# Inverse roots of a last graph stage: logarithm and exponential on ScalarE with a Newton step on VectorE, in place of a power on GpSimd

## The chip, the cores and the metric

The kernel runs on one core of a Trainium2 chip. The metric is device time in microseconds for one launch, the median of several runs. Engines are named as in the profile: PE (TensorE matrix engine) and PEld (its weight loads), DVE (VectorE), ACT (ScalarE), POOL (GpSimd), SP (SyncE, which only issues transfers here). TensorE's clock has two levels, 1.2 and 2.4 GHz; the profile shows the granted share of the full one.

## The reference

Four layers run one after the other on a graph with 50,000 nodes of 128 features and 12,500 edges, sorted by target node. After each layer the node rows are added to the layer's output and normalized. The change touches only the last layer and its normalization:

```
q = x @ Wq + bq;  k = x @ Wk + bk;  v = x @ Wv + bv
logits = sum(q[dst] * k[src], -1) / sqrt(128)
m = segment_max(logits, dst);  p = exp(logits - m[dst])
alpha = p / segment_sum(p, dst)[dst]
L3 = segment_sum(alpha[:, None] * v[src], dst) + x @ Wskip + bskip
y = x + L3
out = (y - mean(y)) / sqrt(var(y) + 1e-05)        # per row of 128
```

## The kernel before

The program is written engine by engine: each engine has its own instruction stream, in an order written out by hand, and the streams meet only through semaphores. The last stage treats only rows that have incoming edges, since the others were finished in the stage before. It works on 25 tiles of 512 edges (4 groups of 128 rows, `R = 4`), in a software pipeline of 28 steps. `Step3(s)` says which tile is where: in step s an engine does `first` for tile g = s, `soft` for tile m = s-1, `back` for tile b = s-2 and `out` for tile o = s-3; `fetch` gathers tile s+6.

What each engine does in one step of the stage, in this order (lines are those of the kernel before):

- **PE** (L994): turns the source rows of tile g (L999); brings the weighted sums and the denominators of tile b back to rows (pG, and L1005 into pT2), for which it waits for the second of DVE's scans on that tile; turns the target rows of g (L1009), for which ACT must have copied the source rows out of pT1; then the products for q (L1012), k (L1014) and the skip term with its bias (helper lines L980, L982). After DVE's product q*k it sums that over the features (L1020) and computes v (L1022).
- **ACT** (L1212): copies the source rows (L1217) and the target rows (L1220) out of pT1; two exponentials for tile m (L1224, L1226); q with its bias (L1230); the copy of the skip term to `base4` (L1233), which waits for L982; the normalized rows of tile o (L1239, four instructions); the penalty for "new segment" (L1244); the scaled logits (L1247), which DVE's next step begins with.
- **DVE** (L1662): for tile o the product -mean*root (`sm`, L1667); for tile m the running segment maximum (scan, L1674) and the differences from it (L1676 to L1680); for tile b the reciprocal, the sum with the skip term, the row statistics and, last, variance + 1e-5 into `vin2` or `vin3` (L1703); for tile g the product q*k (L1708); for tile m the product with v and two scans (L1713, L1718, L1720).
- **POOL** (L764): the power -0.5 of 128x4 variances of tile b (helper at L609, called at L769); four indirect gathers for tile s+6 (helper at L612); four indirect scatters of finished rows of tile o to the output (L781). Each gather and scatter moves 128 rows of 512 bytes.

The roots are made in step s of tile b and are used by DVE at the head of step s+1 and by ACT in step s+1. `r3`, `vin2`/`vin3` and the statistics are double-buffered by tile. A `Steps` object gives several signals of one engine one semaphore, which is why a wait can carry the name of another signal of its chain.

Of the kernel before, what the change touches and what calls it, by code (L numbers as in the profile page):

```python
# [20 lines left out]
ALU = mybir.AluOpType  # L21
ACT = mybir.ActivationFunctionType

P = 128
# [4 lines left out]
R = 4  # L29
# [133 lines left out]
def build(nc, a):  # L163
    ctx = ExitStack()
    with ctx:
        def sb(name, shape, dt=F32):
            return ctx.enter_context(nc.sbuf_tensor(name, shape, dt))
# [4 lines left out]
        def sem(name):  # L172
            return ctx.enter_context(nc.semaphore(name))
# [4 lines left out]
        def f(t):  # L178
            return t.rearrange("p r d -> p (r d)")
# [60 lines left out]
        st = sb("st", [P, 2, 16, 6])  # L240
# [5 lines left out]
        vin2, vin3 = sb("vin2", [P, R]), sb("vin3", [P, R])  # L246
# [3 lines left out]
        r3 = sb("r3", [P, 2, R])  # L250
        sm = sb("sm", [P, 8, R])
        keys = at[:].rearrange("p b r d -> p b (r d)").bitcast(I32)
        sums_at = sb("sums_at", [P, 2, R], I32)
        spare_i = sb("spare_i", [P, R], I32)
        cov = sb("cov", [P, D + 1])
        covE = sb("covE", [P, D + 1])
        bn = sb("bn", [P, 12])
# [55 lines left out]
        def ge(eng, s, v):  # L313

            if not (isinstance(v, int) and v <= 0):
                eng.wait_ge(s, v)
# [102 lines left out]
        def l3_put(o):  # L419

            return e_got[o % 3], E_GOT[o % 3] + 16 * R * (o // 3 + 1)

        l3 = Steps("l3_", "ts td mq mk mm ml mv", "tn", "xs xd q base pen l", "c p", "qk",
                   "m e1 e2 lm num nsc den", "rc z st ag vr", "nm", "pw", "out")
        l3_carry = sem("l3_carry")
        rows_got = [sem("rows_got%d" % k) for k in range(GATHERED)]

# [158 lines left out]
        def _(pool):  # L586
# [21 lines left out]
            def inverse_root(out, in_):  # L608
                return POOL.tensor_tensor(out, in_, mhalf[:, 0:in_.shape[-1]], ALU.pow)  # L609
# [146 lines left out]
            def l3_gather(g):  # L756
                s, _ = l3_got(g)
                for r in range(R):
                    gather(xin6[g % GATHERED][:, r, :], xC, news_i[:, g * R + r:g * R + r + 1], s)
# [2 lines left out]
                l3_gather(g)  # L762

            def l3_step(q):  # L764
                if q.back is not None:
                    b = q.back
                    pool.wait_ge(l3["vr"], l3.at("vr", b + 1))
                    ge(pool, l3["out"], b - 1)
                    inverse_root(r3[:, b % 2, :], (vin2, vin3)[b % 2][:]).then_inc(l3["pw"], 1)  # L769
                if q.fetch is not None:  # L770
                    pool.wait_ge(l3["ts"], l3.at("ts", q.fetch - GATHERED + 1))
                    l3_gather(q.fetch)
                if q.out is not None:
                    o = q.out
                    pool.wait_ge(l3["out"], o + 1)
                    if o == 0:
                        for k in range(3):
                            pool.wait_ge(c_ost[k], XST[k])
                    s, _ = l3_put(o)
                    for r in range(R):  # L780
                        POOL.indirect_dma_start(  # L781
                            a["out"], bass.IndirectOffsetOnAxis(ap=skip_or_dst[:, o * R + r:o * R + r + 1], axis=0),
                            rows3[o % 3][:, r, :], None, bounds_check=N - 1, oob_is_err=False).then_inc(s, 16)

            for s in range(STEPS3):
                l3_step(Step3(s))
# [242 lines left out]
        def _(act):  # L1029
            A = nc.scalar  # L1030
# [179 lines left out]
                act.wait_ge(c_xst[k], XST[k])  # L1210

            def l3_step(q):  # L1212
                g, m, o = q.first, q.soft, q.out
                if g is not None:
                    act.wait_ge(l3["ts"], l3.at("ts", g + 1))
                    ge(act, l3["mv"], l3.at("mv", g - 1))
                    A.copy(f(srcT2[g % 2]), pT1[:]).then_inc(l3["xs"], 1)  # L1217
                    act.wait_ge(l3["td"], l3.at("td", g + 1))
                    ge(act, l3["mm"], l3.at("mm", g))
                    A.copy(f(dstT), pT1[:]).then_inc(l3["xd"], 1)  # L1220
                if m is not None:
                    act.wait_ge(l3["e2"], l3.at("e2", m + 1))
                    ge(act, l3["den"], l3.at("den", m))
                    A.activation(f(fade_e), f(fade), ACT.Exp).then_inc(l3["c"], 1)  # L1224
                    act.wait_ge(l3["lm"], l3.at("lm", m + 1))
                    A.activation(f(gain_e), f(gain), ACT.Exp).then_inc(l3["p"], 1)  # L1226
                if g is not None:
                    act.wait_ge(l3["mq"], l3.at("mq", g + 1))
                    ge(act, l3["qk"], g)
                    A.activation(f(q_row), pm1[:], ACT.Identity, bias=col["bq"]).then_inc(l3["q"], 1)  # L1230
                    act.wait_ge(l3["mm"], l3.at("mm", g + 1))
                    ge(act, l3["z"], l3.at("z", g - 3))
                    A.copy(f(base4[g % 4]), pm4[:]).then_inc(l3["base"], 1)  # L1233
                if o is not None:
                    act.wait_ge(l3["nm"], o + 1)
                    if o >= 3:
                        act.wait_ge(*l3_put(o - 3))
                    for r in range(R):
                        last = A.activation(rows3[o % 3][:, r, :], zz3[o % 3][:, r, :], ACT.Identity,  # L1239
                                            scale=r3[:, o % 2, r:r + 1], bias=sm[:, 6 + o % 2, r:r + 1])  # L1240
                    last.then_inc(l3["out"], 1)
                if g is not None:
                    ge(act, l3["e1"], l3.at("e1", g - 1))
                    A.activation(f(pen2[g % 2]), keep[:, g * G:g * G + G], ACT.Identity, bias=mbig[:], scale=BIG).then_inc(l3["pen"], 1)  # L1244
                    act.wait_ge(l3["ml"], l3.at("ml", g + 1))
                    ge(act, l3["lm"], l3.at("lm", g))
                    A.activation(f(logit), pm3[1][:], ACT.Identity, scale=SM_SCALE).then_inc(l3["l"], 1)  # L1247

            for s in range(STEPS3):
                l3_step(Step3(s))  # L1250
# [3 lines left out]
        def _(dve):  # L1254
            V = nc.vector
# [21 lines left out]
                                   op0=ALU.mult, op1=ALU.add).then_inc(setup_dve, 1)  # L1277
# [384 lines left out]
            def l3_step(q):  # L1662
                g, m, b, o = q.first, q.soft, q.back, q.out
                if o is not None:
                    dve.wait_ge(l3["pw"], o + 1)
                    ge(dve, l3["out"], o - 1)
                    V.scalar_tensor_tensor(out=sm[:, 6 + o % 2, :], in0=mv[:, o % 2, :, 0], scalar=-1.0, in1=r3[:, o % 2, :],  # L1667
                                           op0=ALU.mult, op1=ALU.mult).then_inc(l3["nm"], 1)
                if m is not None:
# [13 lines left out]
                if b is not None:  # L1683
                    dve.wait_ge(l3["tn"], b + 1)
                    V.reciprocal(sm[:, 5, :], pT2[:, 0:R]).then_inc(l3["rc"], 1)
                    dve.wait_ge(l3["rc"], l3.at("rc", b + 1))
                    dve.wait_ge(l3["base"], l3.at("base", b + 1))
                    ge(dve, l3["out"], b - 2)
                    for r in range(R):
                        last = V.scalar_tensor_tensor(out=zz3[b % 3][:, r, :], in0=pG[:, r * D:(r + 1) * D], scalar=sm[:, 5, r:r + 1],  # L1690
                                                      in1=base4[b % 4][:, r, :], op0=ALU.mult, op1=ALU.add)
                    last.then_inc(l3["z"], 1)
                    dve.wait_ge(l3["z"], l3.at("z", b + 1))
                    for r in range(R):
                        last = V.bn_stats(stt[:, b % 2, r, :], zz3[b % 3][:, r, :])
                    last.then_inc(l3["st"], 1)
                    dve.wait_ge(l3["st"], l3.at("st", b + 1))
                    for r in range(R):
                        last = V.bn_aggr(mv[:, b % 2, r, :], stt[:, b % 2, r, :])
                    last.then_inc(l3["ag"], 1)  # L1700
                    dve.wait_ge(l3["ag"], l3.at("ag", b + 1))
                    ge(dve, l3["pw"], b - 1)
                    V.tensor_scalar((vin2, vin3)[b % 2][:], mv[:, b % 2, :, 1], LN_EPS, None, ALU.add).then_inc(l3["vr"], 1)  # L1703
                if g is not None:
                    dve.wait_ge(l3["mk"], l3.at("mk", g + 1))
# [3 lines left out]
                                           op0=ALU.add, op1=ALU.mult).then_inc(l3["qk"], 1)  # L1709
                if m is not None:  # L1710
# [3 lines left out]
                                           op0=ALU.add, op1=ALU.mult).then_inc(l3["num"], 1)  # L1714
# [8 lines left out]
            for s in range(STEPS3):  # L1723
                l3_step(Step3(s))
# [27 lines left out]
```

## Time and profile before

| | |
|---|---|
| median of 3 runs | 2600.45 us (2598.53 to 2601.58) |
| the profiled execution's own time | 2598.2 us |
| its span, first to last instruction | 2596.5 us |
| mean granted TensorE clock | 0.927 |
| busy over the whole span | PE 85%, DVE 82%, POOL 76%, ACT 69% |

The last stage is the last 310 us or so of the span. One row of a timeline is: start in us from the start of the span, duration in us, engine, line, operation, output<-input, count, and in brackets the engine's idle time before it and what ended it. In the view by stretches each pair is busy time and count of instructions, then the mean granted clock as a share of the full one.

### The profile page before, as it was taken

What the parts mean: (1) busy time and instruction counts of PE and PEld (TensorE: products, weight loads), DVE (VectorE), ACT (ScalarE), POOL (GpSimd) and SP (SyncE); (2) the same over time, 40 slices, a digit from 0 to 9 for tenths busy, and PEclk for the clock granted to TensorE, in tenths of its full rate; (3) what the DMA queues carried; (4) which work ended last, traced back from release to release, by engine and by line L of the source; (5) the groups of instructions that cost most, each with busy time, mean ns of one, the idle gap of its engine ahead of it and who ended that gap; (6) DMA issues with size and microseconds to landing.
All of it is one profiled execution on the core that took longest, in us unless ns stands there. A gap on an engine that the chain in (4) does not pass through costs nothing. (4 is left out here: it accounts for less than half of the span.)

```text
span 2596.5 us, 45332 instructions
## 1 busy us (share of the span) xinstructions
PE 2196.4 (85%) x12335; PEld 1579.7 (61%) x12335; DVE 2136.5 (82%) x7960; ACT 1803.0 (69%) x3724; POOL 1967.3 (76%) x1511
## 2 busy tenths in 40 slices
PE   3999999999999999999971366565899999688884
PEld 1777777777777777777761355442566776444442
DVE  3888888888888888888872599867899999868886
ACT  2888888888888887554531377763599999745453
POOL 5888888878888888477773477858877885478875
PEclk9999999999999999999985688877999999988887
DMA  3444433322222221133337766634556666411110
GB/s 74 101 113 113 124 104 90 94 66 71 63 72 64 71 65 55 36 44 43 48 41 206 212 197 194 203 96 130 171 193 212 223 222 203 146 44 36 40 37 25
DMA packets 289700, 281.77 MB, mean 109 GB/s; under 512 B 52606, under 2 KB 201454, under 8 KB 289449
## 3 DMA queue, kind: packets, MB, share of 16 engines
q1 hardware_dynamic: 246249, 234.17, 28.9%
q0 software_dynamic: 43200, 44.70, 9.5%
q8 instruction: 103, 1.69, 0.3%
q14 instruction: 148, 1.21, 0.2%
HBM read 137.89 MB, written 142.34 MB: 108 GB/s over the span
## 5 line engine op out<-in xcount | busy, mean ns | idle before, releaser
L609 POOL TENSOR_TENSOR rn<-chv,mhalf 128x4 f32<-128x4 f32 (+2 forms) x368 | 734.9, 2005 | 271.2 <-DVE chv L1381 100.7
L835 PEld LDWEIGHTS pm<-Wf,gT 128*128 128x128 f32 x3936 | 468.3, 192 | 57.8 <-issue 57.8
L835 PE MATMUL pm<-Wf,gT 128*128 128x128 f32 x3936 | 479.3, 275 | 0.0
L829 PE MATMUL pm3a<-w_n,Wf 128*128 128x512 f32 x492 | 260.6, 611 | 3.1 <-ACT w_n L1085 2.8
L829 PE MATMUL pm3b<-w_n,Wf 128*128 128x512 f32 x492 | 252.2, 594 | 0.0
L1049 ACT ACTIVATE gT<-pm3a,bf1c 128x512 f32<-128x512 f32 x246 | 167.2, 680 | 90.3 <-PE pm3a L829 90.3
L1049 ACT ACTIVATE gT<-pm3b,bf1c 128x512 f32<-128x512 f32 x246 | 167.9, 683 | 13.9 <-PE pm3b L829 5.6
L1053 ACT ACTIVATE oB<-ub,ynm 128x128 f32<-128x128 f32 x392 | 170.5, 486 | 0.0
L794 PE MATMUL pT<-ident,w_xh 128*128 128x128 f32 x932 | 142.8, 276 | 27.8 <-ACT w_xh L1079 14.4
L829 PEld LDWEIGHTS pm3b<-w_n,Wf 128*128 128x128 f32 x492 | 93.0, 190 | 118.9 <-issue 85.8
L794 PEld LDWEIGHTS pT<-ident,w_xh 128*128 128x128 f32 x932 | 112.4, 143 | 83.8 <-issue 64.4
L1079 ACT ACTIVATE w_xh<-xin,rn 128x128 f32<-128x128 f32 x264 | 108.8, 482 | 66.1 <-DVE rn L1434 59.8
L1085 ACT ACTIVATE w_n<-pT,cols 128x512 f32<-128x512 f32 x123 | 94.3, 767 | 74.0 <-PE pT L794 73.7
L1294 DVE BATCH_NORM_STATS2 st<-ub 128x6 f32<-128x128 f32 x652 | 141.6, 279 | 4.3
L1402 DVE TENSOR_SCALAR w_xh<-w_x,rn 128x128 f32<-128x128 f32 x492 | 137.3, 342 | 4.7 <-DVE rn L1396 0.3
L1294 DVE BATCH_NORM_STATS2 st<-w_x 128x6 f32<-128x128 f32 x616 | 134.2, 281 | 4.5
L612 POOL DMA_INDIRECT gr<-in_x_dram,src_i x100 | 98.8, 988 | 48.1 <-DVE src_i L1288 24.8
L800 PE MATMUL pm<-Wg,w_r 128*128 128x128 f32 x984 | 131.7, 277 | 2.4 <-ACT w_r L1073 2.3
L612 POOL DMA_INDIRECT news_i<-newest,src_i x100 | 110.8, 1108 | 23.9 <-issue 23.7
L1360 DVE TENSOR_TENSOR ub<-pm,s2b 128x512 f32<-128x512 f32 x123 | 84.6, 688 | 50.1 <-PE pm L835 50.0
L800 PEld LDWEIGHTS pm<-Wg,w_r 128*128 128x128 f32 x984 | 120.5, 193 | 6.0 <-ACT w_r L1073 5.9
L630 POOL DMA_INDIRECT newest<-pos_i,skip_or_dst x100 | 102.1, 1021 | 24.4 <-issue 24.4
(340 smaller groups left out, 6153.1 us busy)
## 6 DMA issues: line engine op xcount, KB each, us to landing
table_y<-oB SPq DMA_DIRECT2D x97, 256.0 KB
xin<-in_x_dram SPq DMA_DIRECT2D x66, 256.0 KB
table_c<-oA SPq DMA_DIRECT2D x65, 256.0 KB, 2.5
out_dram<-s2b SPq DMA_DIRECT2D x65, 256.0 KB
table_y<-X SPq DMA_DIRECT2D x51, 256.0 KB, 3.7
gT<-table_y SPq DMA_DIRECT2D x38, 256.0 KB, 4.5
xin<-table_b SPq DMA_DIRECT2D x34, 256.0 KB, 3.0
table_b<-s2b SPq DMA_DIRECT2D x33, 256.0 KB
```

Source lines behind the costliest of these rows:

```text
L609: return POOL.tensor_tensor(out, in_, mhalf[:, 0:in_.shape[-1]], ALU.pow)
L612: POOL.indirect_dma_start(dst, None, table, bass.IndirectOffsetOnAxis(ap=index, axis=0)).then_inc(s, 16)
L630: POOL.indirect_dma_start(newest, bass.IndirectOffsetOnAxis(ap=skip_or_dst[:, t:t + 1], axis=0), pos_i[:, t:t + 1], None, bounds_check=N - ...
L794: mm = pe.transpose(out[:, r * P:(r + 1) * P], src(r), ident[:])
L800: mm = pe.matmul(out[:, r * D:(r + 1) * D], lhs[:, r, :], rhs, start=True, stop=True)
L829: pe.matmul(pm3[c % 2][:], Wf1[:, c * P:(c + 1) * P], f(w["n2"][:]), start=True, stop=True).then_inc(mm3_done, 1)
L835: mm = pe.matmul(pm4[:, r * D:(r + 1) * D], gT[:, c, r * P:(r + 1) * P], Wf2[:, c, :], start=(c == 0 and r == 0), stop=(c == 3), skip_grou ...
L1049: A.activation(gT[:, c, :], pm3[c % 2][:], ACT.Gelu, bias=bf1c[:, c:c + 1]).then_inc(gelu_made, 1)
L1053: return A.activation(oB[:, ou % 2, r, :], ub[:, ou % 2, r, :], ACT.Identity, scale=ynm[:, (s - 1) % 2, 0, r:r + 1], bias=ynm[:, (s - 1) % ...
L1079: last = A.activation(w["xh1"][:, r, :], x[:, r, :], ACT.Identity, scale=rn[:, b, 0, 4 + r:5 + r], bias=rn[:, b, 1, 4 + r:5 + r])
L1294: last = V.bn_stats(to[:, r, :], src(r))
L1402: last = V.tensor_scalar(w["xh2"][:, r, :], w["x1"][:, r, :], rn[:, b, 0, 12 + r:13 + r], rn[:, b, 1, 12 + r:13 + r], ALU.mult, ALU.add)
```

## The change

The power on POOL goes. ACT takes the logarithm of the variances and then the exponential of -0.5 times that, which gives a seed y; DVE refines it by y*(1.5 - 0.5*v*y*y) in three small instructions, ahead of the product `sm`. ACT's two instructions stand behind the `base4` copy and ahead of the normalized rows of tile o.

```diff
+        logs, seeds, newton = (sb(n, [P, 2, R]) for n in ("logs", "seeds", "newton"))
...
-                   "m e1 e2 lm num nsc den", "rc z st ag vr", "nm", "pw", "out")
+                   "m e1 e2 lm num nsc den", "rc z st ag vr", "n1 n2 n3 nm", "ln pw", "out")
...  POOL
-                if q.back is not None:
-                    b = q.back
-                    pool.wait_ge(l3["vr"], l3.at("vr", b + 1))
-                    ge(pool, l3["out"], b - 1)
-                    inverse_root(r3[:, b % 2, :], (vin2, vin3)[b % 2][:]).then_inc(l3["pw"], 1)
...  ACT
+                if b is not None:
+                    act.wait_ge(l3["vr"], l3.at("vr", b + 1))
+                    ge(act, l3["n1"], l3.at("n1", b - 1))
+                    A.activation(logs[:, b % 2, :], (vin2, vin3)[b % 2][:], ACT.Ln).then_inc(l3["ln"], 1)
+                    act.wait_ge(l3["ln"], l3.at("ln", b + 1))
+                    A.activation(seeds[:, b % 2, :], logs[:, b % 2, :], ACT.Exp, scale=-0.5).then_inc(l3["pw"], 1)
                 if o is not None:
-                    act.wait_ge(l3["nm"], o + 1)
+                    act.wait_ge(l3["nm"], l3.at("nm", o + 1))
...  DVE
-                    dve.wait_ge(l3["pw"], o + 1)
+                    seed, v = seeds[:, o % 2, :], (vin2, vin3)[o % 2][:]
+                    dve.wait_ge(l3["pw"], l3.at("pw", o + 1))
                     ge(dve, l3["out"], o - 1)
+                    V.tensor_tensor(newton[:, 0, :], seed, seed, ALU.mult).then_inc(l3["n1"], 1)
+                    dve.wait_ge(l3["n1"], l3.at("n1", o + 1))
+                    V.scalar_tensor_tensor(out=newton[:, 1, :], in0=newton[:, 0, :], scalar=-0.5, in1=v,
+                                           op0=ALU.mult, op1=ALU.mult).then_inc(l3["n2"], 1)
+                    dve.wait_ge(l3["n2"], l3.at("n2", o + 1))
+                    V.scalar_tensor_tensor(out=r3[:, o % 2, :], in0=newton[:, 1, :], scalar=1.5, in1=seed,
+                                           op0=ALU.add, op1=ALU.mult).then_inc(l3["n3"], 1)
+                    dve.wait_ge(l3["n3"], l3.at("n3", o + 1))
```

ACT's stream in one step of the last stage, before, from the copy of the skip term to the logits (H holds most of the stage's small arrays):

```order
L1233 COPY H<-pm 128x512 [waits l3_rc,l3_ts]
L1239 ACTIVATE oA<-ub,sm,r 128x128 [waits e_got1,l3_nm]
L1239 ACTIVATE oA<-ub,sm,r 128x128 x3
L1244 ACTIVATE H<-keep,mbig 128x512 [waits l3_m]
L1247 ACTIVATE H<-pm3b 128x512 [waits l3_m,l3_ts]
```

The same place in the changed program:

```order
L1229 COPY H<-pm 128x512 [waits l3_rc,l3_ts]
L1233 ACT_TABLE_LOAD [waits l3_n1]
L1233 ACTIVATE logs<-vin 128x4 [waits l3_rc]
L1235 ACT_TABLE_LOAD
L1235 ACTIVATE seeds<-logs 128x4 [waits l3_ln]
L1241 ACTIVATE w_xb<-w_xhs,sm,r 128x128 [waits e_got2,l3_n1]
L1241 ACTIVATE w_xb<-w_xhs,sm,r 128x128 x3
L1246 ACTIVATE H<-keep,mbig 128x512 [waits l3_m]
L1249 ACTIVATE H<-pm3b 128x512 [waits l3_m,l3_ts]
```

Besides the two small ACTIVATE instructions there are two table loads, one ahead of each, in each of the 25 steps that have a tile b. The compiler puts them there; no line of the diff names them. The first load waits for l3_n1, a signal from a step before; the wait for the variances (l3_rc) is on the logarithm behind it.

DVE's stream at the head of a step, in the changed program (before, the row `sm<-mv,r` stood there alone and waited for l3_pw):

```order
L1670 TENSOR_TENSOR newton<-seeds 128x4 [waits l3_out,l3_ln]
L1672 SCALAR_TENSOR_TENSOR newton<-newton,vin 128x4 [waits l3_n1]
L1675 SCALAR_TENSOR_TENSOR r<-newton,seeds 128x4 [waits l3_n1]
L1678 SCALAR_TENSOR_TENSOR sm<-mv,r 128x4 [waits l3_n1]
L1685 SCALAR_TENSOR_TENSOR s2b<-H,s2b 128x512 [waits l3_m,l3_carry,l3_xs]
```

Each of the four small instructions waits for the one ahead of it; the scan s2b behind them waits for ACT's logits (l3_xs).

## Rows read from the trace of the kernel before

**Rows 1.** Busy time by stretch of the last stage.
```profile
core 0: us, PE busy (x) PEld busy (x) DVE busy (x) ACT busy (x) POOL busy (x), PEclk, DMA share, GB/s
2341.44:2512.30 170.86, 140.93 (x531) 78.24 (x530) 139.22 (x331) 86.81 (x168) 138.11 (x126) 0.86 0.14 40
2512.30:2563.17 50.87, 42.65 (x184) 23.65 (x182) 48.89 (x120) 29.91 (x60) 26.79 (x26) 1.00 0.07 24
```

**Rows 2.** Who waited for whom, 2341.44 to 2512.30: us in total, times, longest.
```profile
DVE sm L1667 <- POOL r L609: 28.8, 15, 2.0
```

**Rows 3.** Timeline of POOL, first and last instructions of one step.
```profile
2486.73 1.06 POOL L609 TENSOR_TENSOR r<-vin,mhalf 128x4 f32<-128x4 f32 x1
2487.98 1.02 POOL L612 DMA_INDIRECT gr<-table_c,news_i  x1 [0.19 <-issue]
...
2497.96 0.98 POOL L781 DMA_INDIRECT out_dram<-w_xb,skip_or_dst  x1 [0.30 <-issue]
```

**Rows 4.** Timeline of DVE, the segment-maximum scans of tiles 2 and 24.
```profile
2310.04 1.30 DVE L1674 TENSOR_TENSOR_SCAN s2b<-H,s2b 128x512 f32<-128x512 f32 x1
...
2563.17 1.28 DVE L1674 TENSOR_TENSOR_SCAN s2b<-H,s2b 128x512 f32<-128x512 f32 x1
```

**Rows 5.** Timeline of all engines, one round from skip copy to skip copy.
```profile
2549.92 0.58 ACT L1233 COPY H<-pm 128x512 f32<-128x512 f32 x1 [2.31 <-PE pm L982]
...
2550.40 1.65 ACT L1239 ACTIVATE w_xb<-w_xhs,sm,r 128x128 f32<-128x128 f32 x4
...
2552.56 0.57 ACT L1247 ACTIVATE H<-pm3b 128x512 f32<-128x512 f32 x1
2552.65 0.14 DVE L1667 SCALAR_TENSOR_TENSOR sm<-mv,r 128x4 f32<-128x4 f32 x1
...
2553.04 0.56 ACT L1217 COPY H<-pT 128x512 f32<-128x512 f32 x1
2553.17 1.28 DVE L1674 TENSOR_TENSOR_SCAN s2b<-H,s2b 128x512 f32<-128x512 f32 x1 [0.38 <-ACT H L1247]
...
2554.35 0.66 PE L794 MATMUL pT<-ident,X 128*128 128x128 f32 x4
...
2555.05 0.58 ACT L1220 COPY H<-pT 128x512 f32<-128x512 f32 x1 [1.44 <-PE pT L794]
...
2555.69 1.12 PE L1012 MATMUL pm<-H,Wq 128*128 128x512 f32 x2 [0.68 <-ACT H L1220]
...
2559.18 0.17 DVE L1703 TENSOR_SCALAR vin<-mv 128x4 f32<-128x4 f32 x1
...
2559.85 0.58 ACT L1233 COPY H<-pm 128x512 f32<-128x512 f32 x1 [2.10 <-PE pm L982]
```

**Rows 6.** Timeline of ACT around the one table load of this stage.
```profile
2290.26 0.59 ACT L1220 COPY H<-pT 128x512 f32<-128x512 f32 x1 [0.75 <-PE pT L794]
2290.86 1.28 ACT L1224 ACT_TABLE_LOAD   x1
2292.15 0.63 ACT L1224 ACTIVATE H<-H 128x512 f32<-128x512 f32 x1
```

**Rows 7.** Groups by line and form, whole span: the smallest instruction on ACT.
```profile
L1156 ACT ACTIVATION_READ_ACCUMULATOR H<-pm 128x1 f32 x25 | 4.7, 190 | 0.0
```

**Rows 8.** Timeline of ACT, skip copy of tile 2, the first step with a tile b.
```profile
2306.52 0.59 ACT L1233 COPY H<-pm 128x512 f32<-128x512 f32 x1 [3.42 <-PE pm L982]
```

**Rows 9.** Timeline of all engines, end of the stage: last variances, first scatter behind them.
```profile
2578.13 0.17 DVE L1703 TENSOR_SCALAR vin<-mv 128x4 f32<-128x4 f32 x1
...
2579.61 1.03 POOL L781 DMA_INDIRECT out_dram<-w_xb,skip_or_dst  x1 [0.20 <-issue]
```

**Rows 10.** Timeline of all engines, PE's leg in a step at the lower clock.
```profile
2451.99 2.07 PE L1012 MATMUL pm<-H,Wq 128*128 128x512 f32 x2 [0.67 <-ACT H L1220]
...
2459.81 0.58 ACT L1233 COPY H<-pm 128x512 f32<-128x512 f32 x1 [3.74 <-PE pm L982]
```

More of the change, by code:

```diff
@@ L1212, in l3_step @@
             def l3_step(q):
-                g, m, o = q.first, q.soft, q.out
+                g, m, b, o = q.first, q.soft, q.back, q.out
                 if g is not None:
@@ L1701, in l3_step @@
                     dve.wait_ge(l3["ag"], l3.at("ag", b + 1))
-                    ge(dve, l3["pw"], b - 1)
+                    ge(dve, l3["pw"], l3.at("pw", b - 1))
                     V.tensor_scalar((vin2, vin3)[b % 2][:], mv[:, b % 2, :, 1], LN_EPS, None, ALU.add).then_inc(l3["vr"], 1)
```

## The prediction

> **What bounds the stage now.** The page's shares of the whole span say little here, since only the last 310 us are touched. I read the stage in this order: the scans of the segment maximum, one a tile, as the stage's beat; busy time by stretch; who waited for whom; then single steps of the timeline. From tile 2 to tile 24 the scans take 2563.17 - 2310.04 = 253.1 us [rows 4], 22 intervals of 11.5 us on average. They are of two kinds, and I cut the stretches at scan starts. From 2341.44 to 2512.30 there are 14 intervals, 170.86 / 14 = 12.20 us each; from 2512.30 to 2563.17 there are 5, of 10.17 us [rows 1]. The first three, up to 2341.44, take 10.5 us each.
>
> In the long stretch DVE waits for the root from POOL at every step, 28.8 us over 15 waits [rows 2]. POOL is late because it is full, not because the power is slow: one step of it runs from the power at 2486.73 over four gathers and four scatters to 2498.94 [rows 3], 12.2 us without a wait; the power and the pause behind it are 1.25 us of that. Behind 2512.30 no gathers are left, POOL has air, and the beat is set by DVE with 48.9 us busy of 50.9 [rows 1].
>
> A third ring matters for this change, though it binds nowhere today: ACT copies the skip term, writes the finished rows and the logits, copies the turned source rows; PE turns the target rows; ACT copies those; PE computes q, k and the skip term; ACT copies the skip term again. One round is 2559.85 - 2549.92 = 9.93 us. It has slack at one place: the copy of the source rows ends at 2553.60 and PE's turn starts only at 2554.35, as PE is on other work [rows 5]. A hand-over from ACT to PE takes 0.06 us (2555.63 to 2555.69), so 0.69 is slack and the ring itself needs 9.24 us.
>
> **What goes.** 25 powers of 1.06 us with their pause leave POOL. Its round becomes 12.2 - 1.25 = 10.95 us, plus the 0.30 us pause that a gather has behind a scatter: 11.25. DVE's wait for POOL goes. If nothing came in its place, the 14 long intervals would fall by 0.95 us each, 13 us in all.
>
> **What comes on DVE.** Three instructions of 128x4, each held by the one before. The nearest row is sm with 0.14 [rows 5], up to 0.17 for vin; with a hand-over some 0.2 us each, 0.6 us a step. Where DVE sets the beat this would cost 0.6 x 8 intervals = 5 us. I cost it at nothing, since the next paragraph makes DVE wait for the logits for longer than that; without that cover the 5 us come back.
>
> **What comes on ACT.** The diff shows two small instructions, but the order of the changed program shows four, with a table load ahead of each. The stage has one load now, 1.28 us long. It starts 0.01 us behind the copy ahead of it and the exponential starts 0.01 us behind the load [rows 6]: a load costs its length and the overlap of some 0.1 us that neighbours otherwise have (the next instruction starts 0.48 us after the start of a 0.58 us copy [rows 5]). The trace has no ACTIVATE on 128x4. Its bounds are 0.19 us, the smallest instruction on ACT [rows 7], and 0.63 for 128x512 [rows 6]; I take 0.25, near the lower, as it has next to no elements. So ACT's addition is 2 x 1.28 + 2 x 0.25 + 0.1 = 3.16 us a step (3.0 to 3.9 by the bounds).
>
> The Trainium skill ("ScalarE: Activation LUTs", What ACT_TABLE_LOAD costs) puts a switch of set at 1283 ns for the load and about 1380 ns of drain. The trace agrees with the first figure and has no room for the second between the copy's end at 2290.85 and the exponential's start at 2292.15. By the page's whole figure the addition would be 5.8 us a step.
>
> **Where it lies.** The four instructions stand between the skip copy and the finished rows, inside the third ring. The variances are no cover and no brake: they are ready 2559.35 - 2553.17 = 6.2 us after a scan's start [rows 5]. In the new rhythm the logits end just before a scan's start (T), the source copy ends at T + 0.5, PE's turn at T + 1.2, the target copy at T + 1.8, and the skip copy starts 2559.85 - 2555.69 = 4.16 us after PE's q product starts: at T + 6.0, ending at T + 6.6. The first load needs no variances and ends at T + 7.9. So all 3.16 us lie on the ring: 9.24 + 3.16 = 12.40 us a round at full clock. That is more than POOL's 11.25 and DVE's 10.0 + 0.6 to 0.8, so this ring sets the beat in every step, the 8 short ones too. ACT is 51% busy in the long stretch [rows 1], which gives no hint of it.
>
> **The sum at full clock**, against the profiled execution:
> - 22 intervals of 12.40 are 272.8 us, against 253.1: +19.7.
> - The first step with a tile b: its skip copy ends at 2307.11 [rows 8]. Behind it come 3.1 us of new work, 0.6 for the penalty and 0.6 for the logits; the scan of tile 2 starts at 2311.4 instead of 2310.04: +1.4.
> - The end: the last variances are ready at 2578.30 and POOL's last eight scatters start at 2579.61, held behind the power in its stream [rows 9]. In the changed program the rows of tile 23 stand behind the last logarithm, load and exponential on ACT, so they start 0.25 + 1.28 + 0.25 = 1.8 us after the variances and end 1.65 us later, at 2581.8 on the old clock: scatters 2.3 us later. +2.3.
> - Together +23.4 us.
>
> **The clock.** In the long stretch the granted clock is 0.86, so some 28% of the time is at 1.2 GHz; in the short one it is 1.00 [rows 1]. At the lower level the leg from the q product to the skip copy is 2459.81 - 2451.99 = 7.82 us [rows 10] instead of 4.16. Today the 3.66 us more are hidden, for POOL's round is longer; on the new ring they count in full. PE's work a step does not change and its share of a 12.4 us beat is as in the long stretch, so I expect the same 0.86 throughout. A leg of 4.8 us (turn, q, k, skip) at a mean of 0.86 takes 5.6: +0.8 a step. Bounds: nothing, if the low stretches fall on the sums and v as several do today, and 1.8 a step, if every second leg is hit. I take 0.6, as part of the low time falls on other work: 22 x 0.6 = 13 us (0 to 40).
>
> Forecast: 23.4 + 13 = +36 us, 2598.2 + 36 = 2634 for a profiled execution. The median of the runs shown is 2.25 us above that execution, so 2636.5. At one clock end it is 2624, at the other 2664.
>
> **Rivals.**
> - **The loads cost nothing** (faster). If a load ended at once, for instance because the table is already held, ACT's addition would be 0.6 us and its ring 9.8. Then POOL's 11.25 binds in 14 intervals and DVE's 10.8 to 11.0 in 8: 157.5 + 87 = 245 us, 8 less than now, and 2592. For it: ACT has half its time free. Against it: the order lists the loads, and the one in this stage takes its 1.28 us [rows 6]. It decides by the pair of loads: below 1.5 us in place of 2.56 the change gains or breaks even. The Trainium skill (same page, Table sets: the hidden batching unit) says that ln and then exp need one load, as one set has both; by that rule this rival would hold. The changed order has two loads a step instead.
> - **A switch costs twice its load**, because ACT must run dry around it. Then 2 x 1.28 more a step, 22 x 2.56 = 56 us, 2693. Against it are the gaps of 0.01 us on both sides of the load [rows 6]; for it only that this is one load, behind which no small instruction stood. By the drain figure cited above it would be 22 x 2.76 = 61 us and 2698.
> - **The clock falls in every leg**: 22 x 3.66 = 81 us on top of 23.4, 2705. For it: the idle time of PE moves from ahead of the sums to ahead of the turn, where the leg begins. Against it: a low stretch comes about every second step today, at nearly the same load.
>
> **How the numbers follow.** Forecast 0.80; loads for nothing 0.05; double switch 0.04; clock in every leg 0.05; something between that ends near today's time 0.03, or just above it 0.03. A measurement of this kernel tells 0.2%, 5.2 us, from no change. The forecast and the two slower rivals lie far above that: slower 0.92, same 0.03, faster 0.05. The range 2615 to 2665 holds the forecast with both ends of its clock term, and below it room for ACT work that is a little shorter than taken; the two slow rivals and the fast one stay outside.
>
> **What would show it.** Right: 50 more table loads of 1.28 us, two in each step with a tile b; scans 12.4 us apart at full clock and 15 to 16 where the leg is slow, in the last intervals too; DVE idle ahead of the scan, released by ACT's logits, for 1 us or more; no wait of DVE for a root; POOL idle ahead of the scatters. Wrong: an interval under 12 us in the long stretch, gaps of over 1 us around a load, variances that come later than the first load's end, or DVE waiting for the seeds ahead of the Newton step.

## The result, and the profile after

The changed kernel takes 2650.13 us (median of 4 runs, 2647.83 to 2651.26) against 2600.31 for the kernel before: ratio 1.0194, 95% interval 1.0181 to 1.0207, so 49.8 us or 1.9% slower. Forecast was 2636.5 with a range of 2615 to 2665 and "slower" at 0.92. The profiled execution has a span of 2645.8 us, 49.3 more than before.

First the last stage by stretches: from the scan of tile 2 to that of tile 24, and from there to the end (the columns of rows 1).

```profile
2304.63:2609.78 305.15, 225.91 (x832) 120.30 (x832) 228.83 (x583) 199.95 (x352) 171.49 (x156) 0.85 0.10 30
2609.78:2645.80 36.02, 2.91 (x12) 2.49 (x12) 12.95 (x43) 11.80 (x22) 15.59 (x16) 0.52 0.07 23
```

The 22 intervals take 305.2 us instead of 253.1 [rows 4], 13.87 each. No engine is fuller for it but ACT, and ACT is only 66% busy: the stage is bound by a ring of engines that wait for each other. The waits of the regular part, 2349.67 to 2609.78, show the ring (who waited <- for whom, us in total, times, longest):

```profile
ACT H L1229 <- PE pm L978: 52.5, 19, 2.9
...
PE pT L790 <- ACT H L1213: 47.6, 19, 3.0
DVE s2b L1685 <- ACT H L1249: 35.7, 19, 1.9
...
DVE newton L1670 <- ACT seeds L1235: 20.2, 19, 1.6
```

In every step of this stretch ACT waits for PE's skip product, PE's turn of the target rows waits for ACT's copy, and DVE's scan waits 1.9 us for ACT's logits. The wait for POOL's root [rows 2] is gone. In its place DVE waits for the seeds in every step, 20.2 us in all, but this wait ends before the one for the logits and costs nothing of its own: the scan behind the Newton step still waits. One round in the timeline of the changed kernel:

```profile
2473.12 0.56 ACT L1213 COPY H<-pT 128x512 f32<-128x512 f32 x1
2473.25 1.28 DVE L1685 TENSOR_TENSOR_SCAN s2b<-H,s2b 128x512 f32<-128x512 f32 x1 [1.88 <-ACT H L1249]
...
2473.74 0.66 PE L790 MATMUL pT<-ident,X 128*128 128x128 f32 x4 [2.43 <-ACT H L1213]
...
2475.07 2.08 PE L1008 MATMUL pm<-H,Wq 128*128 128x512 f32 x2 [0.68 <-ACT H L1216]
...
2476.94 1.51 PE L1010 MATMUL pm<-H,Wk 128*128 128x512 f32 x2
...
2478.37 1.12 PE L976 MATMUL pm<-bsr,ones 1*128 1x512 f32 x2
...
2480.62 0.59 ACT L1229 COPY H<-pm 128x512 f32<-128x512 f32 x1 [2.75 <-PE pm L978]
...
2481.22 1.28 ACT L1233 ACT_TABLE_LOAD   x1
...
2482.52 0.21 ACT L1233 ACTIVATE logs<-vin 128x4 f32<-128x4 f32 x1
2482.74 1.28 ACT L1235 ACT_TABLE_LOAD   x1
...
2484.04 0.20 ACT L1235 ACTIVATE seeds<-logs 128x4 f32<-128x4 f32 x1
2484.15 1.63 ACT L1241 ACTIVATE oA<-ub,sm,r 128x128 f32<-128x128 f32 x4
...
2486.91 1.28 DVE L1685 TENSOR_TENSOR_SCAN s2b<-H,s2b 128x512 f32<-128x512 f32 x1 [1.88 <-ACT H L1249]
```

The two loads lie bare on the ring, each 1.28 us with 0.01 to 0.02 us on either side. The round takes 13.65 us (2473.25 to 2486.91). The leg from the q product to the skip copy is 5.55 us here, against 4.16 [rows 5], because the q product runs at 1.2 GHz (2.08 us instead of 1.12) and the k product partly (1.51 instead of 1.02). Take that away and the round is 13.65 - 1.39 = 12.26 us. The intervals between the scans, worked out from their start times (us, tile 0 to 24):

```
before  9.46 12.36 10.07 10.39 10.94 12.22 12.15 12.23 12.16 12.20 12.16 12.22 12.14 12.58 12.07 12.20 12.16 12.22 12.15 10.08 10.40 10.00 10.39 10.00
after   9.18 11.94 15.20 15.93 13.91 14.23 13.71 13.69 13.67 13.66 13.65 13.66 13.66 13.65 13.66 13.65 13.65 13.65 13.65 13.66 13.65 13.65 13.66 13.65
```

The low stretch is not now and then, as before, but in nearly every step at the same place: the q product takes over 1.5 us for 3 of tiles 1 to 24 in the kernel before, and for 21 of them in the changed kernel.

### The profile page after: what moved, and what is told of

Read it like the earlier page. It is cut to its first block, busy times and chain, and to the rows that moved or that the text cites. A ratio compares the mean times of both kernels' runs of the same rounds, so it can differ in the third digit from the quotient of the medians.

```text
span 2645.8 us, 45482 instructions
## 1 busy us (share of the span) xinstructions
PE 2210.8 (84%) x12335; PEld 1584.1 (60%) x12335; DVE 2148.2 (81%) x8035; ACT 1875.9 (71%) x3824; POOL 1944.8 (74%) x1486
## 4 chain that ended last, share of the span: by engine, by line
DVE 16%; issue 9%; POOL 9%; PE 7%; ACT 6%; DMA 2%; SPq 1%; POOLq 0%; DVEq 0%; ACTq 0%
DVE st L1296 6%; POOL rn L610 4%; DVE oA L1608 2%; POOL newd_i L613 2%; PE pm L1008 2%; POOL gr L613 2%; PE pm L1010 1%; ACT L1233 1%; DVE w_xb L1608 1%; PE pm L978 1%; PE pm L976 1%; DVE w_f L1616 1%; POOL w_hraw L613 1%; DVE ub L1622 1%; PE pT L790 1%
## 5 line engine op out<-in xcount | busy, mean ns | idle before, releaser
L777 POOL DMA_INDIRECT out_dram<-oA,skip_or_dst x68 | 71.5, 1052 | 84.7 <-ACT oA L1241 66.6
```

## The experiments

Each ran with the kernel before on the same chip. The medians of before lie between 2599.99 and 2602.02. The stages ahead of the last do the same work in all (where a table set is named by hand, their own table load moves to the start of the program), yet the first scan of the last stage starts anywhere from 2283.5 (the changed kernel) to 2289.4 us (e4) of the span; single kernels should be compared by their intervals where less than 6 us matters.

**e1, the loads taken out.** A table set that has both functions is put in place by hand, once ahead of the stage.

```diff
             A = nc.scalar
+            A.preload_act_table_set("gelu_and_others")
...
+            A.preload_act_table_set("natural_log_exp_and_others")
+
             def l3_step(q):
```

> The changed kernel with the table of natural_log_exp_and_others put in place once ahead of the last stage (and the one for the gelu once at the start), so that no step loads a table. If the two loads a step are the cost, as the ring account says: ACT's addition falls from 3.0 to 0.4 us a step, the ring to 9.7 us, POOL's eight transfers (11.25 us a step) set the beat while it gathers and DVE (10.8) behind that; 2590 to 2594 us, a little faster than before. If the cost is the place of the logarithm and exponential in ACT's stream, or the Newton step on DVE, the beat stays above 12.2 us and the time above 2600.

2583.63 us, ratio 0.9936 (0.9920 to 0.9953): 66 us under the changed kernel, 17 under the kernel before, and 6 under the lower end of what was expected. The intervals are 10.55 to 10.64 in most steps and 11.76 in three. ACT in one step of e1, where the stage's busy time from tile 2 to 24 is the row behind:

```profile
2445.33 0.59 ACT L1232 COPY H<-pm 128x512 f32<-128x512 f32 x1 [1.94 <-PE pm L978]
...
2445.81 0.21 ACT L1236 ACTIVATE logs<-vin 128x4 f32<-128x4 f32 x1
2446.05 0.20 ACT L1238 ACTIVATE seeds<-logs 128x4 f32<-128x4 f32 x1
2446.16 1.64 ACT L1244 ACTIVATE oA<-ub,sm,r 128x128 f32<-128x128 f32 x4
```

```profile
2308.04:2546.30 238.26, 198.83 (x837) 110.00 (x835) 225.75 (x584) 140.66 (x307) 184.59 (x155) 0.96 0.14 38
```

So the loads are the loss, and without them the change is a small gain. DVE, 95% busy with the Newton step, sets the beat. POOL does not, and this is not because it keeps up. ACT's rows and the first scatter of the same tile, for tile 0 and for tile 15:

```profile
2316.81 1.63 ACT L1244 ACTIVATE oA<-ub,sm,r 128x128 f32<-128x128 f32 x4
...
2321.90 1.29 POOL L777 DMA_INDIRECT out_dram<-oA,skip_or_dst  x1 [0.31 <-issue]
...
2477.95 1.63 ACT L1244 ACTIVATE oA<-ub,sm,r 128x128 f32<-128x128 f32 x4
...
2502.88 1.02 POOL L777 DMA_INDIRECT out_dram<-oA,skip_or_dst  x1 [0.30 <-issue]
```

While it gathers, POOL needs (2502.88 - 2321.90) / 15 = 12.07 us a step, with pauses of 0.3 us only, against DVE's mean of 10.8. It falls behind, from 3.5 us after the rows to 23.3 us, and catches up once the gathers are done. No engine waits for it meanwhile: the gathers are six tiles ahead and the finished rows have three buffers. What tied DVE to POOL's round in the kernel before was the root, which stood in POOL's queue and was needed in the very next step.

**e2, ACT's addition alone.** The power on POOL stays and is used; ACT's logarithm and exponential only cost time.

```diff
+                if b is not None:
+                    act.wait_ge(l3["vr"], l3.at("vr", b + 1))
+                    A.activation(logs[:, b % 2, :], (vin2, vin3)[b % 2][:], ACT.Ln)
+                    A.activation(seeds[:, b % 2, :], mhalf[:, 0:R], ACT.Exp, scale=-0.5)
```

> The kernel before, power on POOL kept and used, with an idle logarithm and exponential of 128x4 added on ACT at the changed kernel's place, each with its table load; their results go nowhere. If ACT's ring is the whole cost: the same 13.65 us a step as the changed kernel and 2648 to 2654 us. If part of the cost comes from the Newton step or from DVE waiting for seeds: clearly less, 2620 to 2640. If the removed power had hidden a gain that the change collects: more than the changed kernel by up to 13 us, 2655 to 2665.

2650.47 us, ratio 1.0193 (1.0176 to 1.0210), intervals of 13.65 to 13.70 from the ninth on: the changed kernel's beat, and its median within 0.4 us. While the loads are there, POOL's relief and the Newton step weigh nothing.

**e3, the same work in another place.** The block with `Ln` and `Exp` is moved up, between q and the skip copy.

```diff
-                    act.wait_ge(l3["mm"], l3.at("mm", g + 1))
-                    ge(act, l3["z"], l3.at("z", g - 3))
-                    A.copy(f(base4[g % 4]), pm4[:]).then_inc(l3["base"], 1)
                 if b is not None:
                     act.wait_ge(l3["vr"], l3.at("vr", b + 1))
...
+                if g is not None:
+                    act.wait_ge(l3["mm"], l3.at("mm", g + 1))
+                    ge(act, l3["z"], l3.at("z", g - 3))
+                    A.copy(f(base4[g % 4]), pm4[:]).then_inc(l3["base"], 1)
```

> The changed kernel with the two loads, logarithm and exponential moved ahead of the copy of the skip term on ACT, where ACT waits for PE (2.75 us a step in the changed kernel). The first load then lies in that wait. Ring account: the way from a scan over the variances (6.2 us) to the next logits is 6.2 + 0.2 + 1.3 + 0.2 + 0.5 + 1.55 + 0.6 + 0.6 = 11.2 us and no longer runs through PE's leg at the lower clock; beat 11.2 to 12.0, total 2592 to 2615. If the loads cost wherever they stand (ACT as a full engine): no change from 2650.

2591.59 us, ratio 0.9971 (0.9959 to 0.9982), with all 50 loads in place. The intervals are 11.02 to 11.18 from tile 2 on. ACT in one step of e3:

```profile
2446.73 0.67 ACT L1226 ACTIVATE H<-pm,cols 128x512 f32<-128x512 f32 x1
2447.41 1.28 ACT L1230 ACT_TABLE_LOAD   x1
2449.01 0.21 ACT L1230 ACTIVATE logs<-vin 128x4 f32<-128x4 f32 x1 [0.32 <-DVE vin L1715]
2449.24 1.28 ACT L1232 ACT_TABLE_LOAD   x1
2450.53 0.21 ACT L1232 ACTIVATE seeds<-logs 128x4 f32<-128x4 f32 x1
2450.64 0.57 ACT L1236 COPY H<-pm 128x512 f32<-128x512 f32 x1
```

The first load is over 0.32 us before the variances come, and the skip copy no longer waits for PE at all. PE's leg has slack, so a low clock in it costs nothing: the granted clock of the stage is 0.93, and no interval is long. The loads are not free here either; with the same order and no loads (e10, below) the time is 8.6 us less.

**e4 and e7, PE kept busy.** Products whose results go nowhere fill PE's wait ahead of the turn, four in e4 and eight in e7.

```diff
                     mm.then_inc(l3["tn"], 1)
+                    if g is not None:
+                        for _ in range(4):
+                            pe.matmul(pm2[:, 0:D], ident[:], Wg1[:], start=True, stop=True)
```

> The changed kernel with four idle 128x128 products (1.1 us at full clock) on PE behind the transposed denominators, where PE waits 2.4 us a step for ACT's copy; results go to a bank that is overwritten later. If the 1.4 us a step beyond the ring at full clock (12.26) come from the clock falling in that wait: the clock stays up in most steps, the beat falls to about 12.3 to 12.6 us, and the total to 2618 to 2630. If the ring is just longer than counted, or the idle time is not what lowers the clock: 2650 or more, up to 20 us more if the filler itself lies on the ring at the lower clock.

> As e4 with eight idle products (2.2 us at full clock), which fill PE's wait wholly. If idle time ahead of the leg lowers the clock: no low stretch in the leg any more. The filler then ends 14.0 us after a scan's start and delays the turn; beat 12.9 us in every step, total about 2628 to 2632. If the clock falls all the same, the filler doubles on the ring: 15 to 17 us a step and over 2670.

e4: 2641.79 us, ratio 1.0161 (1.0144 to 1.0178). Fourteen of its 24 intervals are 12.26 or 12.27 us, the ring at full clock as worked out above; but four are 16.39 or more, 4.13 over it, with the whole leg at 1.2 GHz, and a few lie between. One interval of either kind, with its granted clock of 1.00 and 0.58:

```profile
2324.07:2336.33 12.26, 9.85 (x48) 5.81 (x47) 10.35 (x27) 9.05 (x17) 9.02 (x9) 1.00 0.10 25
2336.33:2352.72 16.39, 15.71 (x50) 8.77 (x50) 10.41 (x26) 9.17 (x17) 9.00 (x9) 0.58 0.09 24
```

e7 (one run, 2646.04): intervals from 12.26 to 15.17, mean 13.57 over tiles 2 to 24; both of its expectations miss. It says less about the leg than e4, since its filler can lie on the ring itself. In the interval of 14.55 us from 2347.94, q runs at full clock; what is slow is the filler, which holds up the turn (ACT's copy ends at 2348.38):

```profile
2347.25 3.51 PE L1005 MATMUL pm<-Wg,ident 128*128 128x128 f32 x16
2350.55 0.82 PE L790 MATMUL pT<-ident,X 128*128 128x128 f32 x4
2352.05 1.12 PE L1011 MATMUL pm<-H,Wq 128*128 128x512 f32 x2 [0.68 <-ACT H L1219]
```

Four products lower the number of legs hit and do not end them; eight do no better. e4 gains 8 us where 20 to 32 were expected. That the 1.39 us are the clock's is shown; that idle time ahead of the turn alone brings it down is not.

**e5 and e6, one load and three.** e1 with loads put back by hand at the place of the first: the diff is e6's, and e5 has only the last of the three lines.

```diff
+                    A.preload_act_table_set("natural_log")
+                    A.preload_act_table_set("exp_and_others")
+                    A.preload_act_table_set("natural_log_exp_and_others")
                     act.wait_ge(l3["vr"], l3.at("vr", b + 1))
```

> As e1, with one table load a step put back in by hand at the place of the first (the same set again). Ring account: 12.26 - 1.28 = 10.98 us a step at full clock; where a low stretch falls into the leg, longer. Beat 11.0 to 11.8, total 2592 to 2608. If the price of loads were not their length but the change of set, it would stay at the 10.6 and 2584 of e1.

> As e1, with three table loads a step by hand, of three different sets. Ring at full clock 13.54 us. If each leg pays for a low stretch as in the changed kernel: 14.9 us a step, total near 2678. If the beat is held at 13.65 us by the clock's own rhythm, as 20 equal intervals in the changed kernel hint: 13.65 again and about 2650, the third load for nothing. If whole legs fall to the lower clock: 17.2 us, 2725.

e5: 2631.19 us, ratio 1.0124 (1.0104 to 1.0143). Its set never changes, and yet the load costs, far over the 2592 to 2608 expected. Three intervals are 10.98 us, as worked out, but the mean from tile 2 to 24 is 13.13, with a granted clock of 0.77. e6: 2719.13 us, ratio 1.0457 (1.0439 to 1.0474), most intervals 17.68 us, which is 4.14 over the 13.54 worked out for full clock, the rest about 16.0. Windows of both, tile 2 to 24:

```profile
2306.23:2595.06 288.83, 242.80 (x841) 129.01 (x840) 228.51 (x583) 172.48 (x330) 173.72 (x155) 0.77 0.11 32
```

```profile
2311.19:2685.16 373.97, 277.36 (x832) 147.34 (x832) 229.23 (x583) 229.88 (x374) 168.89 (x153) 0.66 0.08 24
```

So a load's own time adds up as counted, 1.28 us each: intervals of 10.98 and 12.26 are measured for one load and two, and 13.54 for three is worked out, as no interval of e6 is at full clock. The clock's part does not follow the number of loads: 2.1 us a step with one, 1.4 to 1.6 with two, 3.5 with three (373.97 / 22 - 13.54). It is also the larger part of the loss. The mean step is 10.83 us in e1 and 13.13 with one load, yet the ring of one load needs only 0.15 us more than e1's step; the other 2.15 are the clock's. With two loads the step is 3.04 us over e1's, 1.43 by the ring's length and 1.61 by the clock. The rival that 13.65 us is held by the clock whatever the ring does is out.

**e8 and e9, without the Newton step.** The exponential's result is taken as the root; this leaves out the refinement.

```diff
-                    V.tensor_tensor(newton[:, 0, :], seed, seed, ALU.mult).then_inc(l3["n1"], 1)
...
-                    V.scalar_tensor_tensor(out=r3[:, o % 2, :], in0=newton[:, 1, :], scalar=1.5, in1=seed,
...
-                                           in1=r3[:, o % 2, :],
+                                           in1=seeds[:, o % 2, :],
```

> As e1 without the Newton step: the exponential's result is taken as the root, so the three small DVE instructions and their hand-overs (0.6 us a step) go and the root has only the accuracy of the tables. DVE is 95% busy in e1 and POOL issues without a pause while it gathers. If DVE alone sets e1's beat of 10.6 us: 10.0 us and about 2570. If POOL's eight transfers (10.5 us a step) bind beside it: no change while POOL gathers, 0.5 us a step in the last 5, 2578 to 2583.

> The changed kernel with its loads but without the Newton step (the exponential's result is the root, with the accuracy of the tables only). The prediction costed the Newton step at nothing, as DVE then waits 1.9 us a step for ACT's logits anyway: 2648 to 2652, beat 13.65 us. If DVE's three instructions delay something after all: up to 13 us less, 2636.

e8 (on e1): 2576.34 us, ratio 0.9912 (0.9895 to 0.9928), 7 us under e1 and between its two expectations. Of the intervals 12 are 10.0 us and the others 10.7 to 12.4 but for the first, and in the longer ones DVE again waits for ACT's logits. POOL, at 11.5 us a step while it gathers, lags as in e1 and does not bind. e9 (on the changed kernel): 2653.61 us, ratio 1.0206 (1.0189 to 1.0223), the same intervals of 13.65; its stage starts 5.1 us later in the span than the changed kernel's. The Newton step is free under the loads; without them it costs 3 of the 7 us between tile 2 and 24 (238.3 in e1, 235.1 in e8), the rest lies ahead of it and in the start of the stage.

**e10, e1 and e3 together.**

```diff
+            A.preload_act_table_set("natural_log_exp_and_others")
...
+                if g is not None:
+                    act.wait_ge(l3["mm"], l3.at("mm", g + 1))
```

> The two cures together: no table load in the steps (e1) and the logarithm and exponential ahead of the copy of the skip term (e3). The 0.4 us of the two small instructions leave PE's ring, so a low clock reaches DVE a little less often: beats of 11.8 us become 11.4 or so, once in five steps; 2580 to 2583, 1 to 4 us under e1. If the variances are late for that place (they are ready 6.2 us after a scan's start, the skip copy can start at 6.0): no change or up to 5 us slower than e1.

2582.99 us, ratio 0.9933 (0.9916 to 0.9949), not to be told from e1's 2583.63. With the loads gone the place matters little.

## Why the prediction was right, and where its size was off

- **What bounds before**: the wait for POOL's root in 14 intervals, as read. e1 gives back 17 us against the kernel before with the root taken from POOL.
- **Two loads a step, 1.28 us each, all on the ring**: right, by the timeline after and by e1 (66 us less without them). The small instructions take 0.205 us, not 0.25; the ring at full clock is 12.26 us and not 12.40, as the 12.26 in e4 shows directly. 22 x 12.26 = 269.7, so this term is +16.6 us and not +19.7.
- **The clock**: this is the term that was mis-sized. Taken: 0.6 us a step, 13 in all, between 0 and 40. Measured: 305.2 - 269.7 = 35.5 us, 1.6 a step. The mean granted clock was foreseen (0.85, against 0.86). What failed is the step from the mean to the leg, "part of the low time falls on other work". Once PE's leg was on the ring, the low stretch came at the same point of nearly every round, on q and k (q over 1.5 us in 21 of 24 steps). That the ring's own repetition keeps it there is argued and not shown. The 0.8 from the even spread was too low as well. The 35.5 us lie close to the upper end, 40, that the prediction kept for this term. What brings the clock down there stays open.
- **First step**: +1.4 foreseen, -0.4 measured (11.94 against 12.36 between the scans of tiles 1 and 2): the leg that ran in part at the lower clock before [rows 8] ran at the full one after. **End**: +2.3 foreseen, 36.02 - 33.33 = +2.7 measured, with the last rows behind the last logarithm, load and exponential as described. **Start of the stage**: the scan of tile 1 comes 5.0 us earlier in this execution, with nothing in the change to explain it; the sum 52.0 - 0.4 + 2.7 - 5.0 is the 49.3.
- **Luck in the total**: it is off by 13 us, the clock's term alone by 22.5. The ring (3.1), the first step (1.8) and the early start (5.0) hide the rest.
- **Newton at nothing**: right (e2, e9). **POOL's new round of 11.25 us**: wrong in size and in what hangs on it. The round is longer, 12.07 us in e1, as the four gathers of a step take 4.8 us there instead of 3.9 before. But with the root gone it binds nothing, as POOL may lag. This did not enter the sum, but it made the rival without loads 8 us too slow: 2592 foreseen, 2583.6 measured in e1.
- **The signs**: 50 loads of 1.28 us, DVE waiting over 1 us for the logits and POOL idle ahead of the scatters came as foreseen. Intervals of 12.4 us with some of 15 to 16 did not; nearly all are 13.65. DVE's wait for the seeds, listed as a sign of being wrong, came in every step and was harmless: e2, where DVE uses no seeds, has the same intervals. In the last two tiles the variances come after the first load's end, by 0.84 and 4.46 us of waiting.
- **The rivals**: the loads are not free, and a switch does not cost double: 0.01 to 0.03 us stands ahead of each of the 50 and 0.01 to 0.02 behind, but for the two that end before their variances are there. The Trainium skill ("ScalarE: Activation LUTs", Table sets: the hidden batching unit) has one load serve ln and exp; the trace of e1 agrees, once the set with both is named by hand, and the changed kernel's 50 loads are what comes of leaving it to the compiler. The clock in every leg came true in place but not in size: 1.4 us a leg and not 3.66. Most steps of e6 show what it looks like in full.

## What to carry to other kernels

Read the built instruction order for table loads before moving a transcendental to ScalarE. A function that seems to share a table with the ones around it may be given another set on each use; naming a common set took 66 us off here. Ask also what a result's place in a queue ties together: POOL's round held DVE back only while the next step needed something from it. Ask next whether the new work stands inside a ring of waits or inside a wait: e3 pays for the same 50 loads mostly in a gap of ACT and is 0.3% faster than before, although ACT is as busy as in the changed kernel. Once a TensorE leg is on the ring, price it at the lower clock too, and not at the stage's mean.

## What the runs showed of the hardware

- An ACT table load takes 1.283 us in all of the 50, also where the set is the one already there (e5).
- ACTIVATE on 128x4 takes 0.20 to 0.21 us; the power on POOL over the same data takes 1.05.
- The granted clock can settle into a step: the last 18 intervals lie within 13.65 to 13.71 us, with q at 1.2 GHz (2.08 us) and the first skip product at 2.4 (1.12 us) in the round shown. With one load a step the stage ran at a granted clock of 0.77, with two at 0.85, with three at 0.66, with none at 0.96; why one gives a lower clock than two stays open.
- With the leg wholly at 1.2 GHz a round grows by 4.13 us, in e4 (12.26 to 16.39). The longest intervals of e5 (15.10 to 15.13 against 10.98) and of e6 (17.68 against the 13.54 worked out) lie as far above.
